# Address tables of the joined edge pipeline: eight entries at a time, in different steps

### Which function is being tuned?

```python
h = relu(layernorm(x))
x_l = (h @ W_l + b_l).reshape(n, H, F);  x_r = (h @ W_r + b_r).reshape(n, H, F)
m = leaky_relu(x_l[src] + x_r[dst] + (ea @ W_e).reshape(-1, H, F), 0.2)
alpha = einsum('ehf,hf->eh', m, att)              # a self loop for each node besides
ex = exp(alpha - segment_max(alpha, dst)[dst])
out = segment_sum(x_l[src] * (ex / segment_sum(ex, dst)[dst])[..., None], dst)
x = x + relu(batchnorm(out.mean(heads) + bias))
h2 = relu(layernorm(x))
x = x + segment_sum(h2[src], dst) / max(deg, 1) @ w_l.T + h2 @ w_r.T + b
```

### Which lines change?

Each address table is loaded eight entries at a time. On TensorE, with two tiles a step, the loads for node block, turn target and bank then fall in steps 0, 1 and 2 of four, one in each. In the loop and the last stretch the table's group is given as already loaded, so no load stands at the head of a pass: the registers keep what the pass before put there. The node table now holds finished addresses (block * 264 + 6634) from a new row in DRAM and SBUF, and the address is taken a step ahead with the others. The sources' index table is made four steps earlier in the projection stage; SyncE loads the gather indices before it waits for the relative positions, and waits for the flags only at their first use.

```diff
-KEYS, FLAGS, SOURCES = 14, 18, 6
+KEYS, FLAGS, SOURCES = 14, 18, 2
...
+    v(V.tensor_scalar(over3, bcl, float(MC), float(XO), ALU.mult, ALU.add))
+    v(V.tensor_copy(tI4[:, 2, :], over3))
...
+        dma(S, bankD[3, 0:NS].rearrange("(k p) -> p k", p=128), tI4[:, 2, :], dB)
...
+    dma(S, banks_of[2], bankD[3:4, 0:NS], dB)
...
     dSt.wait(S)
-    dFl.wait(S)
-    dM.wait(S)
...
-        def __init__(self, eng, tab, i, name, top, span=G, some=16):
+        def __init__(self, eng, tab, i, name, top, span=G, some=16, there=None):
...
-            self.regs, self.group = self.made[name], None
+            self.regs, self.group = self.made[name], there
...
-    load_rel_turned(ds(0, 1), 0)
     for h in range(4):
         S.dma_start(mS[:, h, :], srcD[:, 16 * h:16 * h + 16]).then_inc(ix[h].s, 16)
+    dM.wait(S)
+    load_rel_turned(ds(0, 1), 0)
...
                     s2f.take(S)
+                    dFl.wait(S)
...
         def some(i, mode, steps):
-            block = Table(P, bT, i, "pb", NB - 1, 64)
-            bank, turns = Table(P, banks_of[0], i, "sl", 3072, 64), Table(P, banks_of[1], i, "gt", 3456, 64)
-            to, at = {}, {}
+            known = mode != "first"
+            node = Table(P, banks_of[2], i, "pb", XO + (NB - 1) * MC, 64, 8, -1 if known else None)
+            bank = Table(P, banks_of[0], i, "sl", 3072, 64, 8, -2 * LAG // 8 if known else None)
+            turns = Table(P, banks_of[1], i, "gt", 3456, 64, 8, (2 - 2 * LAG) // 8 if known else None)
+            to, at, xr = {}, {}, {}
 
             def addresses(p):
 
+                if active(p, mode, 1):
+                    xr[p] = [ahead(P, BIG[:, ds(node(2 * p - 2 + t), MC)]) for t in range(2)]
...
             def score(p, t):
                 j = 2 * p + t
-                xr = ahead(P, BIG[:, ds(block(j) * MC + XO, MC)])
...
-                ins = P.matmul(m, ohT[:, (j // 4) % 2, j % 4, :], xr, start=False, stop=True)
+                ins = P.matmul(m, ohT[:, (j // 4) % 2, j % 4, :], xr[p + 1][t], start=False, stop=True)
...
         def some(i, mode, steps):
-            block, bank = Table(A, bT, i, "ab", NB - 1, 64), Table(A, banks_of[0], i, "ak", 3072, 64)
-            turns = Table(A, banks_of[1], i, "an", 3456, 64)
+            known = mode != "first"
+            block = Table(A, bT, i, "ab", NB - 1, 64, 8, -2 * LAG // 8 if known else None)
+            bank = Table(A, banks_of[0], i, "ak", 3072, 64, 8, -2 * LAG // 8 if known else None)
+            turns = Table(A, banks_of[1], i, "an", 3456, 64, 8, (2 - 2 * LAG) // 8 if known else None)
```

More of the change, by code:

```diff
@@ L72, in build @@
     sm = sb("sm", [128, 17, NB])
-    bT, *banks_of = (sm.rearrange("p k b -> p (k b)")[32 * t:32 * t + 1, 0:NS].bitcast(i32) for t in range(3))
+    bT, *banks_of = (sm.rearrange("p k b -> p (k b)")[32 * t:32 * t + 1, 0:NS].bitcast(i32) for t in range(4))
     sc2 = sb("sc2", [128, 5])
@@ L88, in build @@
     tabD = dram("tabD", [2, NS], i32)
-    bankD = dram("bankD", [3, NS + 1], i32)
+    bankD = dram("bankD", [4, NS + 1], i32)
     tab3D = dram("tab3D", [3, NS], i32)
@@ L230, in build @@
     tI, tI3, slot = sb("tI", [128, 3, 13], i32), sb("tI3", [128, 13], i32), sm[:, 6, 0:13]
-    tI4, tI5 = sb("tI4", [128, 2, 13], i32), sb("tI5", [1, 2], i32)
+    tI4, tI5 = sb("tI4", [128, 3, 13], i32), sb("tI5", [1, 2], i32)
     v(V.tensor_copy(tI[:, 0, :], cnt))
```

### What did one profiled run look like?

One profiled execution on the slowest core, in us unless ns is written; L12 is line 12 of the kernel. 1 busy time (PEld: TensorE's weight loads), 2 busy tenths in 40 slices (PEclk: granted clock), 3 DMA queues, 4 the chain that ended last, 5 costly groups with the idle time before them and its releaser, 6 DMA issues. The chain is left out here.

```text
span 5708.1 us, 75071 instructions
## 1 busy us (share of the span) xinstructions
PE 3731.7 (65%) x17303; PEld 2757.3 (48%) x17304; DVE 2783.0 (49%) x5085; ACT 1834.3 (32%) x6626; POOL 3187.0 (56%) x3281
## 2 busy tenths in 40 slices
PE   4999999999999999999999978531112212112121
PEld 3777777777777777777777746420000000000000
DVE  7666666666666666666666638731111111111112
ACT  2355454455554555554455444410000000000000
POOL 3655555555555555555555500057777777777777
PEclk9999999999999999999999968765555555555555
DMA  8222222222222222222222201141111111111112
GB/s 108 62 57 52 54 53 53 56 52 54 56 53 53 52 56 54 53 55 54 53 53 57 53 13 39 44 61 40 40 40 40 40 40 40 40 40 40 40 40 60
DMA packets 532967, 284.57 MB, mean 50 GB/s; under 512 B 434923, under 2 KB 453125, under 8 KB 532667
## 3 DMA queue, kind: packets, MB, share of 16 engines
q0 software_dynamic: 104800, 134.17, 12.5%
q1 hardware_dynamic: 402862, 137.72, 10.6%
q10 hardware_dynamic: 25005, 10.02, 1.1%
HBM read 264.71 MB, written 16.05 MB: 49 GB/s over the span
## 5 line engine op out<-in xcount | busy, mean ns | idle before, releaser
L1495 POOL DMA_INDIRECT BR<-g2D,mS x1564 | 1482.2, 948 | 705.6 <-issue 694.4
L1522 PE MATMUL PS<-BR,ZR 128*128 x1664 | 391.0, 339 | 1555.4 <-SPq L1472 1516.5
L668 POOL DMA_INDIRECT ZR<-hD,mS x832 | 828.9, 996 | 889.2 <-PEq L730 625.5
L668 POOL DMA_INDIRECT AL<-hD,mS x832 | 829.4, 997 | 686.1 <-PEq L730 439.8
L735 PE MATMUL PS<-BR,AL 128*128 128x329 f32 x3328 | 1119.1, 459 | 114.2 <-issue 76.8
L893 DVE SCALAR_TENSOR_TENSOR PS<-PS,a 128x528 f32<-128x528 f32 x832 | 595.1, 715 | 1055.4 <-PE PS L718 1055.4
L717 PE MATMUL PS<-Wz,AL 128*128 128x264 f32 x3328 | 1052.7, 398 | 78.4 <-issue 78.3
L1537 DVE TENSOR_TENSOR ZR<-PS,ZR 128x512 bf16<-128x512 f32 x416 | 287.0, 691 | 1613.9 <-PE PS L1522 1613.5
L1522 PEld LDWEIGHTS PS<-BR,ZR 128*128 128x128 bf16 x1664 | 173.0, 104 | 1773.2 <-SPq L1472 1563.9
L718 PE MATMUL PS<-BR,AL 128*128 x3328 | 1016.0, 387 | 0.0
L735 PEld LDWEIGHTS PS<-BR,AL 128*128 128x128 f32 x3328 | 624.4, 195 | 376.8 <-issue 153.6
(11 more groups left out here) (298 smaller groups left out, 3669.6 us busy)
## 6 DMA issues: line engine op xcount, KB each, us to landing
BR<-relD SPq DMA_DIRECT2D x209, 256.0 KB
ZR<-ea SPq DMA_DIRECT2D x832, 32.0 KB
AL<-ea SPq DMA_DIRECT2D x832, 32.0 KB
BR<-g2D,mS POOLq DMA_INDIRECT x1564, 2.5
ZR<-hD,mS POOLq DMA_INDIRECT x832, 2.4
AL<-hD,mS POOLq DMA_INDIRECT x832, 2.5
AL<-hD SPq DMA_DIRECT2D x28, 224.0 KB, 2.7
BR<-flagD SPq DMA_DIRECT2D x52, 64.5 KB
```

Source lines behind the costliest of these rows:

```text
L668: Q.indirect_dma_start(Z(j)[:, 0:64], None, hD, bass.IndirectOffsetOnAxis(mS[:, j // 16, j % 16:j % 16 + 1], 0)).then_inc(g1[k], 16)
L1495: Q.indirect_dma_start(ring3[:, j * 192:j * 192 + 192], None, g2D, bass.IndirectOffsetOnAxis(mS[:, (j // 16) % 4, j % 16:j % 16 + 1], 0)). ...
L1522: ins = P.matmul(sums, oh3[:, (j // 4) % ONES, j % 4, :], rows, start=False, stop=False, skip_group_check=True)
```

### How fast was the old version?

| | before |
|---|---|
| median of 3 runs | 5715.69 us (5714.72 to 5716.29) |
| profiled execution | 5709.44 us, span 5708.1 us |
| granted TensorE clock, mean | 0.801 |
| PE busy | 3731.7 us (65%) |
| DVE, ACT, POOL busy | 2783.0, 1834.3, 3187.0 us |
| first and last start of the sums (L735) | 222.8 and 3417.9 us |

### What did the forecast say?

TensorE was taken to set the pace in the edge pipeline, with time falling only where it stands idle. 5715.7 less 70 (double loads), 38 (heads) and 3 (earlier gathers) gave about 5605 us, range 5565 to 5650.

### Did it help?

Change in run time: -2.7%.

| | before | after |
|---|---|---|
| median | 5715.20 us (4 runs) | 5561.30 us (4 runs, 5560.37 to 5562.61) |
| ratio | | 0.9732, 95% interval 0.9715 to 0.9749 |
| profiled span | 5708.1 us | 5561.3 us |
| pipeline's first turn on TensorE | 149.7 us | 158.5 us |
| first sums to last sums | 222.8 to 3417.9: 3195.1 us | 230.8 to 3273.2: 3042.4 us |

The kernel became 2.7% faster, by more than forecast: 5561.3 us lies just under the range's lower end of 5565. All of the gain is between the first and the last sums (152.7 us less). The start came 8 us later, the part behind changed by 2 us.

A forecast was written before the change was run, and what follows sets the result against it.

The forecast's parts named there:

- The forecast's opening: In the joined edge pipeline TensorE sets the pace: one step of six matrix products every 3.34 us without idle.
- Two loads back to back: One step in eight, before its second score: 99 waits of 0.8 us, 77.2 us in all, about 70 expected back.
- The heads: Head of each pass: loads go, jump and semaphores stay; 1.5 us times 25 passes, 38 us, allowing 10 to 70.
- Eight entries a load: In TensorE's steps: at most one load, of eight entries, per step, taken as hidden like the bank load of sixteen.
- its way to a slower kernel: In consecutive TensorE steps, every second of 24 loads a pass costs 0.8 us: 250 us lost, 5855 us; chance 0.03.
- The start: Pipeline start: gather indices load earlier, TensorE's entry stays held by VectorE; gathering further ahead, worth 0 to 5 us, say 3.

### Why was the prediction right in its places and wrong in its sizes?

The forecast was 5605 us (5565 to 5650) against a measured 5561.3 us. It rested on this: in the edge pipeline TensorE is the pace, it stands still only for its own instruction stream, in two places, and both are register loads of address tables. The places and the direction were right. The two sizes were too small, and two costs were left out. The main cause of the 154 us is that TensorE's register loads no longer stand back to back or at the head of a loop: with only the heads' loads taken out of the kernel before, it took 5609.6 us (94.7 less than its kernel before), with only the node load moved to another step 5607.0 us (97.2 less).

The account in one pass of 32 steps, by the traces: 123.11 us before, minus 3.44 (no loads at the head), minus 3.87 (loads in different steps), plus 1.46 (eight entries instead of sixteen), gives 117.26; measured 117.22. The first two parts add without loss: together 7.31 us, and the kernel with both and sixteen entries has a pass 7.35 us shorter. The forecast's opening, a step every 3.34 us, holds for the plain steps; those with other work take up to 4.25 us, and the mean step was 3.85 us before and 3.66 us after. The six products that it gave a step are six groups of rows; the program issues eight products. Its sum rests on neither.

- **Two loads back to back, forecast 70 us.** The forecast multiplied the listed idle, 99 waits of 0.8 us, and took off a tenth. The period of such a step is 4.37 to 4.49 us against 3.34 to 3.36 us without the second load: 1.0 to 1.15 us, 4.3 us a pass, 111 us in 26 passes. The idle in a row is counted from the listed end of the product ahead, and that end is later than the moment the next product could start: in the full pipeline a 0.61 us group is followed after 0.44 us. So the row shows 0.8 us where about 1.06 us is lost. The Trainium skill's page "Perfetto Trace Analysis", section "Per-instruction lifecycle: what the profiler-reported window actually captures", says that TensorE's reported end is an estimate from the instruction's size and an SBUF delay; the 0.61 us groups that start 0.44 us apart agree. Moved alone, the load gave back 97 us, since at the head it then stood in front of the sums, whose idle grew from 2.83 to 3.63 us.
- **The heads, forecast 38 us, at 1.5 us each.** This is the step that failed most. It left to the jump and the closing of semaphores the larger part of the head's 4 us, on no row. With the loads alone removed the head's idle fell from 2.83 to 0.48 us and the pass by 3.44 us: 86 us in 25 passes, and 9 us more at the first head and in the last stretch. Jump and semaphores show 0.5 us of idle, 0.66 us by the distance of starts. A part of the price was the clock, which the forecast's 2.45 instead of 1.27 us showed without being read so: before, the step that begins at the head had a granted clock of 0.66 to 0.74 in 24 of 26 heads (a mix of 1.2 and 2.4 GHz), behind 2.5 to 2.9 us of idle; without the loads it had 1.00 in all 26, behind 0.3 to 0.6 us. That step became 1.17 us shorter on average, the one that ends at the head 2.32 us; how much of the 1.17 us is the clock's was not separated. A load there costs more than in mid-pass: one put in front of the head's sums lengthened the idle by 0.80 us, whereas a single load of sixteen in mid-pass shows nothing. That nothing is queued ahead of it at the head is a reading of this, not a measurement. The Trainium skill's page "Perfetto Trace Analysis", section "Sequencer Loop", says that the sequencer pushes engine instructions into a queue and works on control instructions itself; that one load is hidden behind queued products, and two are not, agrees with it.
- **Eight entries a load, forecast as harmless.** The forecast named the danger as its way to a slower kernel, every second load visible for 0.8 us, and set it aside because one load of sixteen was hidden. It holds in a small part: with sixteen entries instead of eight a pass was 1.46 us shorter, 36.5 us in all, and the ratio to before 0.9678 instead of 0.9732. In steps 6 and 22 VectorE holds TensorE for 0.44 us, and the load that follows shows: the step takes 4.66 us, against 4.08 us with sixteen entries and no load in it. The hidden load that served as evidence stood in a step without such a wait. In steps 12 and 28 a load shows by 0.2 us with no wait listed.
- **The start, forecast 3 us better.** It came 8.8 us later (149.7 to 158.5 us). The forecast looked at the gathers and not at the table that the change adds, whose store stands in SyncE's queue ahead of the positions that the projection stage waits for. Without the table, all else as changed, the pipeline began at 146.7 us; on the same chip it began at 154.1 us with the table and sixteen entries, and at 147.1 and 147.4 us in the two kernels with one half of the change alone, which have neither the table nor the early gathers. So the table costs some 7 us. From the first table store to the positions the queue took 50.0 to 52.7 us in the four kernels without it, 54.8 and 58.6 us in the two with it; that is a part of the 7 us, and the rest was not followed. What the earlier gathers are worth is not resolved: from the pipeline's first turn to the first sums it took 73.1, 75.3 and 73.4 us in three kernels without them, 72.3, 73.7 and 70.0 us in three with them.

In the sum: 147 us from 25 passes, 5.5 us from the steps before the first and behind the last head, 2 us behind the pipeline, less 8 us at the start, is 147 us of span; the medians differ by 154 us, as the profiled run of the kernel before was one of its shorter ones (5709.44 us). In the forecast's own terms: the heads gave 86 to 95 us instead of 38, the loads taken apart 97 to 111 us instead of 70, smaller loads took 37 us instead of nothing, and the start took 8 us instead of giving 3.

Open: step 28 grew from 3.34 to 3.84 us; with sixteen entries it takes 3.65 us, with address arithmetic instead of the table 3.52 us, and no row names a cause. What the loads on ScalarE cost was not separated from those on TensorE, and the ScalarE wait after the head (0.69 to 1.08 us) remains in every kernel.

### What carries over to other kernels?

Where an engine's row says that it waited for "issue", list the control work in its stream between the two rows and ask how far the engine had been fed ahead at that point: here one register load was free in mid-pass, two in a row were not, and one right behind a wait for another engine or at the loop's head was not either. Here fewer, larger loads in different steps were better than more, smaller ones, and registers carried the tables across the jump. Look at the granted clock of the stretch behind a long idle as well: the idle can cost more than its own length. Size such a loss by the distance between the starts of the same row in successive steps, not by the listed idle; and count a new small table's store as queue time of the engine that issues it.

### What did the runs show of the hardware that was not expected?

- A loop's jump with the closing of TensorE's semaphores, without loads behind it, showed 0.5 to 0.6 us of idle, and a step of 4.00 instead of 3.34 us.
- Two register loads back to back on TensorE lengthened a step of 3.34 us by 1.0 to 1.15 us; one of sixteen entries in mid-pass by nothing to be seen; one put in front of a loop head's sums added 0.80 us of idle.
- Behind 2.5 to 2.9 us of listed idle at the head the granted TensorE clock of the step that follows was 0.66 to 0.74 in 24 of 26 heads; with the node load in front of the sums, behind 3.3 to 3.7 us, it was under 1.00 in 20 of 26; behind 0.3 to 0.8 us, in the four kernels without loads there, in none.
- A table of 1664 single words, stored from 128 partitions, added 1682 DMA packets; SyncE's queue reached the next stage's positions 3 to 6 us later with it.
